# An attention stage pipelined one step deep instead of two, with its order on the engines rewritten

**Profiler page.** The page is one execution under the profiler, slowest core; times in us unless marked ns, Lnnn a source line. Parts: engine busy times, 40 slices in busy tenths (PEclk is TensorE's granted clock), DMA queues, the critical chain, the costliest instruction groups (busy, mean ns, idle before and its releaser), DMA issues.

```text
span 1358.4 us, 28858 instructions
## 1 busy us (share of the span) xinstructions
PE 1298.7 (96%) x9996; PEld 1255.3 (92%) x9996; DVE 892.6 (66%) x1709; ACT 842.0 (62%) x1875; POOL 570.9 (42%) x489
## 2 busy tenths in 40 slices
PE   7899998899999899999979999799999999999997
PEld 5777777899999899999979999799999999999996
DVE  3556775575555567768685533277777888777884
ACT  6787776433443343444535655388888888888884
POOL 3433577247643333553442177213333333333334
PEclk9999999999999999999978999899999999999999
DMA  9332422466667867876543256367777777777774
GB/s 311 100 112 99 141 73 81 149 173 169 182 161 201 248 189 217 222 216 173 169 141 116 87 176 225 107 211 223 233 244 237 230 228 221 227 242 241 232 228 84
DMA packets 133870, 248.56 MB, mean 183 GB/s; under 512 B 18496, under 2 KB 111024, under 8 KB 119472
## 3 DMA queue, kind: packets, MB, share of 16 engines
q1 hardware_dynamic: 100752, 197.92, 43.1%
q0 software_dynamic: 32608, 49.70, 17.4%
q10 hardware_dynamic: 448, 0.17, 0.1%
HBM read 170.03 MB, written 73.52 MB: 179 GB/s over the span
## 4 chain that ended last, share of the span: by engine, by line
PE 74%; ACT 10%; POOL 6%; DMA 3%; issue 3%; DVE 2%; SPq 1%; POOLq 0%; ACTq 0%; DVEq 0%
PE bank L719 63%; ACT area L947 6%; POOL xs L1753 5%; PE bank L683 3%; PE bank L625 3%; DMA xr<-xs 1%; PE bank L760 1%; ACT area L940 1%; ACT AR L920 1%; ACT xt L927 1%; PE bank L571 1%; PE bank L615 1%; PE bank L672 1%; DMA mask<-in_mask 1%; PE bank L563 0%
## 5 line engine op out<-in xcount | busy, mean ns | idle before, releaser
L719 PE MATMUL bank<-x_h,w_h 128*128 128x256 f32 x1392 | 404.5, 291 | 1.3 <-DVE x_l L1322 0.7
L719 PE MATMUL bank<-x_h,w_l 128*128 128x256 f32 x1392 | 396.9, 285 | 0.0
L719 PE MATMUL bank<-x_l,w_h 128*128 128x256 f32 x1392 | 396.7, 285 | 0.0
L719 PE MATMUL bank<-w_h,h_h 128*128 128x256 f32 x1392 | 394.7, 284 | 0.0
L719 PE MATMUL bank<-w_l,h_h 128*128 128x256 f32 x1392 | 394.0, 283 | 0.0
L719 PE MATMUL bank<-w_h,h_l 128*128 128x256 f32 x1392 | 394.0, 283 | 0.0
L1317 DVE TENSOR_TENSOR w_l<-raw,w_h 128x1024 fp32r<-128x1024 f32 x224 | 264.9, 1237 | 18.5 <-ACT w_h L901 18.5
L719 PEld LDWEIGHTS bank<-x_h,w_h 128*128 128x128 f32 x1392 | 270.5, 194 | 1.8 <-DVE x_l L1322 1.0
L719 PEld LDWEIGHTS bank<-x_l,w_h 128*128 128x128 f32 x1392 | 270.4, 194 | 0.0
L719 PEld LDWEIGHTS bank<-x_h,w_l 128*128 128x128 f32 x1392 | 269.8, 194 | 0.0
L719 PEld LDWEIGHTS bank<-w_h,h_l 128*128 128x128 f32 x1392 | 267.3, 192 | 0.0
(11 more groups left out here) (227 smaller groups left out, 1700.7 us busy)
## 6 DMA issues: line engine op xcount, KB each, us to landing
raw<-in_W1b SPq DMA_DIRECT2D x39, 1024.0 KB
raw<-in_W2b SPq DMA_DIRECT2D x39, 1024.0 KB, 5.2
xr<-xs SPq DMA_DIRECT2D x71, 256.0 KB, 5.0
xs<-fill SPq DMA_DIRECT2D x26, 680.0 KB, 8.2
raw<-in_W1a SPq DMA_DIRECT2D x16, 1024.0 KB
raw<-in_W2a SPq DMA_DIRECT2D x16, 1024.0 KB, 5.8
b2b<-in_b SPq DMA_DIRECT2D x39, 128.0 KB, 4.5
X<-in_x SPq DMA_DIRECT2D x4, 1024.0 KB, 11.0
```

The lines of the kernel that those rows point to most:

```text
L719: last = mm(dst, lhs(c, p), rhs(c, q), start=(c == 0 and n == 0), stop=(c == chunks - 1 and n == 2))
```

**Old kernel.**

- median of 3 runs: 1364.41 us (1363.63 to 1364.98)
- the profiled execution: 1360.01 us, its span 1358.4 us
- PE busy over the span: 1298.7 us (96%)
- DVE, ACT, POOL busy: 892.6, 842.0, 570.9 us
- setup, up to the first scores: 0 to 21.23 us
- attention stage, first scores to first expert product: 21.23 to 238.87 us
- both mixtures of experts: 238.87 to 1358.4 us

**Reference program.**

```python
x = _ln(text, ln_gamma)
q = (x @ Wq) ...; k, v = split(img @ Wkv)        # null row in front of k and v
sim = einsum('bhid,bhjd->bhij', q * sc, k * sc)  # where(mask, sim, -max)
attn = softmax(sim, axis=-1)                     # max, exp, sum, divide
out = einsum('bhij,bhjd->bhid', attn, v)
return _ln(out @ Wo, out_gamma)                  # then tanh, + normed x, gate, routing, experts
```

**Modification.**

1. `att_step` has group s scored in step s and its probabilities transposed and attended in step s+1, normalised in s+2: 17 steps instead of 18. All later parts (`gate_turn`, `gate`, routing, scatters, stores to `acc1`, the first two expert loads) move one step earlier.
2. PE's order: scores' first half, transposes, scores' second half, then the rest, for u = 0 and for u = 1 in the same way.
3. The exponentials lose their accumulator output; VectorE sums each half with one reduction of 128x624. `sums` and `heads` of u = 0 are in the group's own step, those of u = 1 in the next.
4. ACT's order: copy 0, `normed`, `turned`, folds, exponentials 0, `tanh`, copy 1, folds, exponentials 1.
5. The 24 folds lie in steps 0 to 2 (four at each place).
6. Setup: the mask's bias is made behind the statistics of batch 0; the values go to banks 0, 3, 4 and 5; the wait for `v_ev` is at the first fold.

```diff
+        KV_BANKS = ((0, 1, 2, 3), (0, 3, 4, 5))
-        FOLD_ENDS = (0, 4, 8, 12, 16, 18, 20, 22, FOLDS)
+        FOLD_ENDS = (0, 4, 8, 12, 16, 20, FOLDS)
...
-                if s in (NP_ - 1, NP_ + 1):
-                    k = (s - NP_ + 1) // 2
+                if s in (NP_ - 2, NP_):
+                    k = (s - NP_ + 2) // 2
...
-                    if kv:
-                        pe.wait_ge(k_ev, q + 1)
+                    if kv and q == 2:
+                        pe.wait_ge(m_ev, 2)
...
             kv_product(1)
             pe.wait_ge(consts, NCONST)
-            pe.wait_ge(v_ev, NQ)
...
+                if A:
+                    scores(0, 0)
                 if Bs:
                     prob_t(0)
                 if A:
-                    scores(0)
+                    scores(0, 1)
...
+                folds(s, 0)
+                if s == NP_:
+                    x_turn(0, 0)
                 if Bs:
                     attend(0)
-                folds(s, 0)
-                if s == NP_ + 1:
-                    x_turn(0, 0)
+                if A:
+                    scores(1, 0)
                 if Bs:
                     prob_t(1)
                 if A:
-                    scores(1)
+                    scores(1, 1)
+                if s >= 3:
+                    gate(s - 3)
                 folds(s, 1)
-                if s >= 4:
-                    gate(s - 4)
                 if Bs:
                     attend(1)
-            for s in range(NP_ + 2):
+            for s in range(NP_ + 1):
                 att_step(s)
...
-                        last = A_(head, head, ACT.Exp, bias=smax[par][u][:, h:h + 1], accum_out=ssum[u][:, h:h + 1])
+                        last = A_(head, head, ACT.Exp, bias=smax[par][u][:, h:h + 1])
...
-            v.wait_ge(mask_in, 16)
-            link(ve.tensor_scalar(maskb[:, :, 1:NK], mask8[:].rearrange("p (b n) -> p b n", b=B), FMAX, -FMAX, ALU.mult, ALU.add))
             v.wait_ge(q_in, 16)
...
+                def sums(i, u):
+                    v.wait_ge(exp_ready, 2 * i + u + 1)
+                    link(ve.tensor_reduce(ssum[u][:], score[i % 2][u][:, 0:SK].rearrange("p (h n) -> p h n", n=NK), AX.X, ALU.add))
+                    if i:
+                        v.wait_ge(prob_ready, 2 * i - 1 + u)
                     ve.reciprocal(srec[u][:], ssum[u][:]).then_inc(rec_ready, 1)
 
                 if C:
-                    norm_start(s - 3)
-                if s == NP_ + 1:
+                    norm_start(s - 2)
+                if s == NP_:
                     x_rest(0, 0)
                 if M:
-                    sums(0)
+                    sums(s - 1, 1)
                 if A:
                     mask_and_max(0)
+                if s in (7, 11):
+                    choose_one((s - 7) // 4)
+                    choose_two((s - 7) // 4)
                 if s in (8, 12):
-                    choose_one((s - 8) // 4)
-                if s in (9, 13):
-                    place((s - 9) // 4, bank[0])
-                if M:
-                    sums(1)
+                    place((s - 8) // 4, bank[0])
+                if A:
+                    sums(s, 0)
                 if s in (8, 12):
-                    choose_two((s - 8) // 4)
-                if s in (9, 13):
-                    pick_places((s - 9) // 4)
+                    pick_places((s - 8) // 4)
                 if A:
                     mask_and_max(1)
-                if s >= 4:
-                    logits(s - 4)
+                if s >= 3:
+                    logits(s - 3)
...
+                def heads(i, u):
+                    pool.wait_ge(rec_ready, 2 * i + u + 1)
+                    sc = score[i % 2][u][:, 0:SK].rearrange("p (h n) -> p h n", n=NK)
+                    po.tensor_tensor(sc, sc, srec[u][:].unsqueeze(2).broadcast_to([P, H, NK]), ALU.mult).then_inc(prob_ready, 1)
+                if M:
+                    heads(s - 1, 1)
                 if C:
...
                     po.tensor_tensor(rstd[:], var[:], nhalf[:], ALU.pow).then_inc(rstd_ready, 1)
...
+                scatter(s, 0)
+                if A:
+                    heads(s, 0)
                 if C:
...
+                    po.tensor_tensor(a, z[par][:], a, ALU.add).then_inc(a_ready, 1)
                 scatter(s, 1)
```

More of the change, by code:

```diff
@@ L419, in _ @@
             sp.dma_start(out[T:T + SPARE, :].rearrange("(h p) d -> p h d", p=P), fill[:, :, 0:D]).then_inc(filled[0], 16)
-            for s in range(NP_ + 3):
+            for s in range(NP_ + 2):
                 copy_step(s, s % 2)
@@ L649, in att_step, with scores @@
                 par = s % 2
-                A, Bs = 0 <= s < NP_, 2 <= s < NP_ + 2
-                def scores(u):
-                    if u == 0:
+                A, Bs = s < NP_, 1 <= s
+                def scores(u, half):
+                    if u == 0 and half == 0:
                         if s < TPB // 2:
@@ L658, in scores @@
                             pe.wait_ge(fold_ev, folds_before_scores(s // 4))
-                    if s or u:
+                    if half == 0 and (s or u):
                         pe.wait_ge(score_ready, 2 * s + u)
[L661 to L666, removed]
@@ L667, in scores @@
-                    last.then_inc(score_ps, 1)
+                    for k in range(KC):
+                        src = xt0[:, s, k] if s < TPB // 2 else xt[s // 4 - 1][:, k, s % 4 * R:(s % 4 + 1) * R]
+                        last = mm(bank[1 + half][:, 0:SK // 2], src[:, u * P:(u + 1) * P],
+                                  MQ[:, s // 4, k, half * SK // 2:(half + 1) * SK // 2],
+                                  start=(k == 0), stop=(k == KC - 1))
+                    if half:
+                        last.then_inc(score_ps, 1)
@@ L1416, in _ @@
             text_terms(others)
+            v.wait_ge(par_in, 16 * NPAR)
             att_step(2)
             text_shift(2, others)
-            v.wait_ge(par_in, 16 * NPAR)
             att_step(3)
-            for s in range(4, NP_ + 2):
+            for s in range(4, NP_ + 1):
                 att_step(s)
@@ L1761, in scatter @@
                     return
-                r = 0 if s < 14 else 1
-                if part == 0 and s in (10, 14):
+                r = 0 if s < 13 else 1
+                if part == 0 and s in (9, 13):
                     pool.wait_ge(a_ready, 4 * (r + 1))
@@ L1766, in scatter @@
                     pool.wait_ge(filled[0], 16 * (2 + 2 * -(-G1 // FILL)))
-                first = TPB * r + sum(sum(SCATTERS[t]) for t in range(10 + 4 * r, s)) + part * SCATTERS[s][0]
+                first = TPB * r + sum(sum(SCATTERS[t]) for t in range(9 + 4 * r, s)) + part * SCATTERS[s][0]
                 scatter_rows(xs1, first, SCATTERS[s][part], rows_out[r])
```

124 lines of the change are left out of this document (56 added, 68 removed).

**After the run.** The kernel now needs 0.68% less time.

The changed kernel takes **1356.62 us** (median of 5, 1354.95 to 1357.80); the kernel before, on the same chip, 1364.98 (median of 5, 1363.63 to 1368.96). The ratio is 0.9932, with a 95% interval of 0.9914 to 0.995. Forecast were 1358.0 and 6.4 us less; measured are 8.4 less between the medians. The profiled execution took 1356.62 us, its span is 1355.1.

What follows compares the result with a forecast made beforehand. PE's own work was taken as the floor; start 19.3 + work 200.0 + idle and clock 1.0, 3.6, 1.5, 3.4, 3.7 gave 232.5, 6.4 us under 238.87, so 1364.4 - 6.4 = 1358.0 us, range 1351.5 to 1366.

Steps and rivals of the forecast that it cites:

- Start: Setup: with mask and value evictions out of the way, first scores start at 19.3 us instead of 21.23.
- Work: PE in the stage: same matmuls, transposes and folds, 201.69 us busy less 1.69 lost to a lower clock, 200.0.
- Idle in a regular step: Regular steps: the new loop through all engines takes 10.9 us, under PE's 11.21, so PE idles 0.
- the new loop becomes the bound: Rival, regular steps: slow heads and the tiny operation's collision make the loop 12.05 us, total 1369; chance 0.13.
- Steps 0 and 1: First two steps: PE and ACT still hand folds back and forth, PE idles 1.0 us (0 to 2).
- Step 2: Step 2: PE waits 3.6 us (0 to 5) for POOL's `heads`, queued behind its 8.01 us power.
- The 1.5 for the clock: Behind step 2's wait for POOL: PE's clock drops to its lower level, costing 1.5 us (0 to 3).
- The rival that a short wait leaves the clock alone: Clock after waits: it need not drop, alone giving 1356.5 us; part of the hidden-waits rival, 1350 to 1353, chance 0.13.
- Routing: Steps with `place`, `pick_places`, `give_slots`: overfilled VectorE delays `norm_start`, 1.7 us a batch, 3.4 in all (0 to 9).
- Last step: Last step: no scores fill it, so PE waits 1.1, 1.6 and 1.0 us, together 3.7 (2 to 6).
- It doesn't do what it says: Rival, stage end: POOL's moved scatters end the stage, not shortened, 1364 us; chance 0.20 shared with the routing and step-2 rival.
- 5.6 us of collisions and 1.5 for the clock twice more: Rival, routing and step 2: VectorE collisions kept and low clock twice more, 1364.5 us; chance 0.20 shared with the scatters rival.

Runs made afterwards that it cites:

- b1_dvesums: The kernel before the change, still two steps deep, with only the softmax denominators moved from ACT's accumulator reads to VectorE sums: 1354.96 us against 1365.52, ratio 0.992.
- a3_unsplit: The changed kernel with each half's scores in one piece behind the transposes: 1357.78 us against 1365.52 for the kernel before, ratio 0.9942.
- a1_accum: The changed kernel with ACT's accumulator reads back and VectorE's sums removed, order kept: 1357.56 us against 1365.52 for the kernel before, ratio 0.9936.
- c2_route: The changed kernel with `give_slots` one step later, behind the first maximum of steps 9 and 13: 1355.66 us against 1366.66 for the kernel before, ratio 0.9926.
- c1_pow: The changed kernel with POOL's power on 48 columns cut into three on 16, in steps 2, 4 and 6: 1352.41 us against 1366.66 for the kernel before.
- a2_setup: The changed kernel with the old setup (mask first, values in banks 0 to 3, wait ahead of the scores): 1358.21 us against 1365.52 for the kernel before.
- c3_wpart: The changed kernel with ACT's `w_part` ahead of exponentials 1 and, in the last step, `sums` ahead of `x_rest`: 1353.51 us against 1366.66 for the kernel before.
- d1_memset: c2_route with VectorE's tiny one-column addition (L286) made a memset: 1354.17 us against 1364.91 for the kernel before the change, ratio 0.9931.
- d4_again: The changed kernel run again, unaltered: 1355.90 us against 1364.91 for the kernel before the change, ratio 0.9942.
- d3_best: The changed kernel with power in three, last-step `sums` first, `give_slots` and `w_rest` moved, tiny addition a memset: 1346.53 us against 1364.91 for the kernel before.

**Why the prediction was right.**

*What bounds the kernel.* Right: PE's work is the floor and the gain is idle time. It was read right, too, which loop made the wait; what wasn't asked is how little would break it. The prediction treats the pipeline's order and the move of the sums as one cure. `b1_dvesums` shows that the second is enough by itself.

*Start.* The step that failed: "so the value product starts at 15.1 and, 4.15 long (16.08 to 20.23), ends at 19.3". The mask no longer held up VectorE, but the next thing that was late was not the last key eviction (12.85 here): it was a transfer. `wqT` itself landed at 11.4, VectorE prepared it until 13.9, and the values' weights landed at 16.8. Timeline of the kernel after:

```profile
11.43 0.43 DVE L1166 SCALAR_TENSOR_TENSOR wqT<-wqT,gb 128x256 f32<-128x256 f32 x1 [9.82 <-DMA wqT<-in_WqT]
...
13.90 2.36 PE L564 MATMUL bank<-area,wqT 128*128 128x156 f32 x16 [1.91 <-DVE wqT L1171]
...
16.82 4.41 PE L557 MATMUL bank<-area 128*128 128x308 f32 x16 [0.56 <-DMA area<-in_Wkv]
```

The setup is as early as its loads, and these move: the load of `wqT` took 9.3 us from issue to landing here and 6.2 in the profile of before. In `a3_unsplit`, where it took 6.0, the first scores start at 19.67, near the forecast. They start between 19.67 and 21.07 in the eleven kernels with the new setup (mean 20.4), and at 21.23, 21.64 and 21.88 in the three with the old one (mean 21.6). The setup's part is thus about 1.1 us in the mean, not 1.9.

*Work.* Too much by 2.3, and this is the mis-sized term that saved the sum. The prediction took PE's busy time of the stage before as work. A part of it was the tail of what stands ahead of a wait. The four transposes ahead of the attended product last 0.60 us, but when nothing waits the product starts 0.44 behind their start, and the product then takes 2.16 to the next start; behind a wait it takes 2.26. Timeline of PE in a regular step of after:

```profile
84.01 0.60 PE L616 MATMUL bank<-ident,AR 128*128 128x128 f32 x4
84.45 2.32 PE L684 MATMUL bank<-VW,area 128*128 128x256 f32 x10
86.61 0.69 PE L664 MATMUL bank<-MQ,X 128*128 128x312 f32 x2
```

So 0.16 and 0.10 come on top of the 0.51 shown: a wait listed at 0.51 cost 0.77 (11.72 less 10.95). The regular step was forecast at 11.21. The kernel before has 15 such waits ahead of an attended product and the kernel after 8, which makes 1.8 of the 2.3; another 0.35 is the end of the window, put at 238.87 instead of 238.52.

*Idle in a regular step.* Right, 0, but nearer to the edge than forecast: copy 1 ends at 89.96 and the attended product starts at 90.06. The size of the exponentials was right: eight heads in 2.11 us (2.0 forecast). Timeline of ACT and DVE in the kernel after:

```profile
91.33 2.11 ACT L952 ACTIVATE area<-area,smax 128x78 f32<-128x78 f32 x8 [1.38 <-DVE smax L1366]
```
```profile
88.55 0.80 DVE L1371 TENSOR_REDUCE ssum<-area 128x8 f32<-128x624 f32 x1 [2.18 <-ACT area L952]
...
92.51 0.16 DVE L286 TENSOR_TENSOR cell_v<-cell_v 128x1 f32<-128x1 f32 x1 [1.13 <-PE bank L684]
```

The sums take 0.80 us each, and the first lies in time in which VectorE waits for ACT; the tiny operation is at 0.16, as POOL's addition lies earlier (90.86). The Trainium skill (VectorE: DVE Perf Modes, Rules for kernel authors) calls a `tensor_reduce` the slowest VectorE operation and has authors consider a restructuring where it is on the hot path; in the regular step here the two sums cost nothing, for no wait of PE is left. The rival *the new loop becomes the bound* was close: with the accumulator reads back and the sums gone the loop is 11.32 (`a1_accum`); its 12.05 was for reads and sums together, which no run has. It fell, as the heads take 2.11 and as the collision with POOL, the other half of its price, appears only where the order puts it there (`c2_route`).

*Steps 0 and 1.* 0.5 of the 1.0 (0.26 twice).

*Step 2.* Right in cause, place and size: 3.62 against 3.6, shown by `c1_pow`. That the size is right although everything lies 1.9 us later than forecast comes from both sides of the wait having moved with the first scores. The 1.5 for the clock stood in the wrong place, and that the term fits is luck: the 1.6 measured are the loss in the last attended half that the kernel before had too (1.69), and that the prediction had taken out of the work. In the profile of after the granted clock was 1.00 behind this wait and 0.59 (next to the lower of the two levels, 1.2 of 2.4 GHz) behind one of 0.77 in the last step. The rival that a short wait leaves the clock alone was true of step 2 in this profile and in `c2_route`, and false in `a1_accum`, `a2_setup`, `a3_unsplit`, `c3_wpart`, `d1_memset` and `d4_again`. The Trainium skill (TensorE: Matmul & The Clock Gate, Part 1) would have a short wait leave the clock as it is; the 4.03 us behind waits of 1.58, 1.20 and 0.77 within 8 us don't agree.

*Routing.* 2.95 idle against 3.4. The steps grew by more, 4.2 for both batches beyond the matmuls that count slots, for the reason of the term *Work*. Not forecast were the two steps with `w_rest` (0.62 idle, 1.2 in length). The sentence that `w_part` "was on the chain; it now lies in ACT's slack" holds, in the profile of after, but only one of the two operations of a weight part was looked at; the one on VectorE was left out. Once the other waits are gone `w_part` has no slack left in step 13 (`d3_best`).

*Last step.* 3.55 against 3.7. *It doesn't do what it says* fell: no product waits for a scatter.

*The rivals' prices.* Two don't follow from their own terms. 5.6 us of collisions and 1.5 for the clock twice more give 1366.6, not 1364.5. Ten us less idle time gives 1348, not 1350 to 1353. Neither enters the forecast.

The forecast of the stage's end was thus right to 0.6 us with two errors of about 2 in it, of opposite signs. The mechanism was right: the loop, the new wait for POOL and the routing steps were all found. That the total is this close is luck. Of the 8.4 us between the medians, 6.6 stand in the two profiles; the rest lies within the scatter of the runs and isn't explained.

**What to carry to other kernels.**

When a loop through several engines is a little longer than the busiest one's work, first take one cheap term out of the loop and look at the floor. Here 0.77 us a step was all there was to gain, and one moved reduction gave it in the old order, at 209 us a stage, as the rebuilt pipeline did at 211.

A shallower pipeline takes away the cover of every long operation that is queued ahead of the new critical one: go through each engine's queue for such operations (an 8 us power, a block of routing, a weight's remainder) and cut or move them with the change. That was worth as much again (9 us) as the change.

When a prediction sums busy time, count starts, not durations: what stands ahead of a wait shows a tail that vanishes with the wait.

**What was not expected of the hardware.**

- A VectorE addition of one column took 1.39 us instead of 0.16 when POOL's addition of 128x512 ran, and ended with it; a memset took 0.06 within the same POOL operation.
- The clock behind the same wait is not the same from run to run: behind 3.62 us in step 2 the transposes took 0.77 (two profiles) or 0.93 to 1.33 (five), and the step 1.7 to 3.0 us more; behind 0.77 us in the last step the attended half took 2.42 to 4.63. What decides it stays open.
- The load of `wqT`, 512 KB, took 6.0 to 9.5 us from issue to landing in 14 profiles.
